# First half of the slot embeddings in two quarters, the second loaded behind x's first group and normalised on GpSimd

## The chip, the cores and the metric

The kernel runs on the 8 cores of one Trainium2 chip. Each core works on its own share and none waits for another. The metric is the device time in microseconds of the slowest core. Engines are called by their usual names: TensorE (PE in the profile, its weight loads PEld), VectorE (DVE), ScalarE (ACT), GpSimd (POOL), and SyncE (SP), which here only issues transfers.

## The reference, cut to what matters

One layer of x + 0.5 ffn(norm(x)), then attention, then the same feed-forward again. The change touches only what the first feed-forward needs before it can form its logits: both sides of `logits` are normalised, and the slot side is also scaled.

```python
x  = layernorm(x, norm_g, norm_b)                         # x: (4, 2048, 256)
se = layernorm(slot_embeds, slot_g, slot_b) * scale       # (16, 64, 256), 1024 slots
logits   = einsum("bnd,esd->bnes", x, se)
dispatch = softmax(logits, axis=1)
combine  = softmax(logits.reshape(B, N, -1), axis=-1)
slots    = einsum("bnd,bnes->besd", x, dispatch)
# 16 experts: gelu(slots Wg + bg) * (slots Wu + bu), times Wd, + bd
out      = einsum("bns,bso->bno", combine, eout)
```

## The kernel before

A core holds x as 16 tiles of 128 tokens in 4 groups (GT = 4 tiles each), and the 1024 slots as NSC = 8 tiles of 128. KD = 2 is the number of 128-wide pieces (k = 0, 1) of the 256 channels. HC = 4 is half of the slot tiles; a half of the slots is 512 columns once it is turned.

A product in float32 is made of three matmuls on parts: every operand is split in a high part (`emb_hi`, `xT_hi`) and a rest (`emb_lo`, `xT_lo`), and `three` issues high x high, high x low, low x high, each 128x128 by 128x512 (L1253 to L1255). So before the first logits a core must load, take statistics, normalise, turn on TensorE (transposes against `ident`), and split, both for the slots and for the first group of x.

All engines walk through one list, `plan()`, and each runs the functions that it has for a step, in that order. There is no scheduler: what stands earlier in the list is issued earlier on each engine's queue, and the engines wait for each other on semaphores. The setup, as it stands before:

- SP (`setup`): embeddings tiles 0-1, embeddings tiles 2-3, x tiles 0-1, x tiles 2-3 (256 KB each), embeddings tiles 4-7, x's second group (512 KB each), then the attention weights, the other groups of x, biases and the first expert weights. All go through one queue.
- Statistics of the slots (`slot_stats`, half h): VectorE takes BN_STATS of each tile (L748) and aggregates (L751); GpSimd forms variance + eps and its power -0.5 (L632, L634).
- `slot_norm`: VectorE forms the negated mean (L756); ScalarE normalises the four tiles of half 0 (L1037); in half 1 ScalarE takes two and VectorE two (L760).
- x's first group (`first_stats` L806, `token_stats` L818, L821, GpSimd L672, L674; `token_norm` VectorE L830, L835 for tiles 0-1 and ScalarE L1068 for tiles 2-3).
- `vectors` turns the small parameter vectors on TensorE (L1269, L1271) and VectorE copies them out (L725). That VectorE instruction stands ahead of the statistics of x tiles 2-3.
- `slot_transpose` turns four tiles of the embeddings (L1282), `token_transpose` those of x (L1306). `slot_weights` on VectorE applies gains and offsets out of PSUM (L769, 128x512). `setup_weights` splits: ScalarE `emb_hi` (L1056) and `xT_hi` (L1059), VectorE `emb_lo` (L782) and `xT_lo` (L785), in turns of slots and x for k = 0 and k = 1.
- Then come the logits u = 0 to 3 (slot tiles 0-3 with x's first group), each six matmuls, into banks 0 to 3. After u = 3 TensorE turns the second half of the embeddings. Meanwhile VectorE has gone through the second half's statistics, the row products of the first half (L798, L801), L756, L760, and the statistics of x's second group (L818, L821), and then takes the second half's `slot_weights`.
- `warm_up(n)` issues n idle transposes of `ident` (L1263).

Of the kernel before, what the change touches and what calls it, by code (L numbers as in the profile page):

```python
# [25 lines left out]
P = 128  # L26
# [31 lines left out]
FIRST = 4  # L58
EO_LO = D + 2
# [200 lines left out]
def plan():  # L260
    steps = [("setup", 0), ("slot_stats", 0, 0), ("warm_up", 0, 10), ("first_stats", 0), ("slot_norm", 0, 0), ("vectors", 0), ("warm_up", 0, 6), ("gains", 0)]
    steps += [("token_stats", 0, 0), ("shift_rows", 0), ("slot_transpose", 0, 0), ("token_norm", 0, 0), ("slot_weights", 0, 0), ("slot_weights", 0, 1)]
    steps += [("token_transpose", 0, 0), ("warm_up", 0, 4), ("first_parts", 0), ("shift_rows_out", 0), ("slot_stats", 0, 1), ("slot_shift", 0, 0)]
    steps += [("slot_norm", 0, 1), ("logit_out", 0, 0), ("logit_out", 0, 1), ("token_stats", 0, 1)]

    after = {3: [("slot_transpose", 0, 1)] + [("attention_weights", 0, n) for n in range(len(WA))] + [("setup_weights", 0, 1), ("logit_out", 0, 2), ("logit_out", 0, 3)]
# [16 lines left out]
def macaron_kernel(nc, prm, out):  # L283
# [129 lines left out]
    pick_step, su_neg_done = sem_set("pick_step su_neg_done")  # L413
    emb_rest_done, log_table = sem_set("emb_rest_done log_table")
# [65 lines left out]
    def _(sp):  # L480
# [69 lines left out]
        def set_aside(f):  # L550

            sp.wait_ge(emb_lo_done, 2 * KD)
# [60 lines left out]
    def _(pool):  # L613
# [15 lines left out]
        def slot_stats(f, h):  # L629
            half = slice(h * HC, (h + 1) * HC)  # L630
            pool.wait_ge(su_mv_done, (h + 1) * HC)
            pool.tensor_scalar(su_var[:, half], su_mv[:, half, 1], 1.0, EPS, ALU.mult, ALU.add).then_inc(su_var_done, 1)  # L632
            pool.wait_ge(su_var_done, h + 1)
            pool.tensor_tensor(su_rstd[:, half], su_var[:, half], minus_half[:, half], ALU.pow).then_inc(su_rstd_done, 1)  # L634
# [82 lines left out]
        each({"setup": setup, "slot_stats": slot_stats, "gains": slot_gains, "decay": decay, "setup_biases": setup_biases,  # L717
# [4 lines left out]
    def _(dve):  # L722
# [19 lines left out]
        def slot_stats(f, h):  # L742
            tiles = range(h * HC, (h + 1) * HC)
            dve.wait_ge(emb_loaded[2 * h], DMA)
            for t in tiles:
                if t == HC // 2:
                    dve.wait_ge(emb_loaded[1], DMA)
                dve.bn_stats(su_stats[:, t, :], emb[:, t, :]).then_inc(su_stats_done, 1)  # L748
            dve.wait_ge(su_stats_done, (h + 1) * HC)
            for t in tiles:  # L750
                dve.bn_aggr(su_mv[:, t, :], su_stats[:, t, :]).then_inc(su_mv_done, 1)  # L751

        def slot_norm(f, h):
            half = slice(h * HC, (h + 1) * HC)
            dve.wait_ge(su_rstd_done, h + 1)
            dve.scalar_tensor_tensor(out=su_neg[:, half], in0=su_mv[:, half, 0], scalar=-1.0, in1=su_rstd[:, half],  # L756
                                     op0=ALU.mult, op1=ALU.mult).then_inc(su_neg_done, 1)
            if h == 1:
# [4 lines left out]
        def slot_weights(f, n):  # L763
            h, k = divmod(n, KD)
            half = slice(h * HALF, (h + 1) * HALF)
            if n == 0:
                dve.wait_ge(gain_step, 3)
            dve.wait_ge(emb_tr, n + 1)
            dve.tensor_scalar(weights[:, k, half], bank[2 + n][:, :], gains[:, k:k + 1], offsets[:, k:k + 1],  # L769
                              ALU.mult, ALU.add).then_inc(slot_weights_done, 1)  # L770

        def setup_weights(f, h):

# [847 lines left out]
```

## Time and profile before

| what | us |
|---|---|
| median of 3 runs | 489.79 (489.75 to 490.79) |
| the profiled execution, its own time | 489.86 |
| its span on the slowest core, core 3 | 488.1 |
| spans of the 8 cores | 486.2 to 488.1 |
| TensorE busy in the span of core 3 | 471.9 (97%) |
| VectorE / ScalarE / GpSimd busy | 305.1 / 284.0 / 144.6 |

A span runs from the first to the last instruction of a core; the execution's own time is 1.8 us more than the longest span. In the chain that ended last TensorE holds 86% of the span. In the first slice of 12.2 us the page shows PE at 5 tenths, and at 8 or 9 tenths in nearly all others.

### The profile page before, as it was taken

The page shows a single profiled execution, that of the slowest core. Times are in us where ns is not written, and L with a number is a line of the kernel's source. Part 1 is how long each engine was busy: PE and PEld are TensorE (multiplying, and loading weights), DVE is VectorE, ACT ScalarE, POOL GpSimd, SP SyncE. Part 2 cuts the span into 40 slices and gives each one's busy share as a digit, 9 for nine tenths or more (in the row PEclk, how much of TensorE's full clock was granted, in tenths as well). Part 3 has the DMA queues.
Part 4 walks back from the last instruction along what each step waited for, and adds up shares of the span by engine and source line. Part 5 has one row for each costly group of instructions (what it writes and reads, how often), then busy time and mean ns, then how long its engine had stood idle before and what let it go on. Part 6 is the DMA issues. An engine that isn't in the chain of part 4 may idle for free.

```text
span 488.1 us, 7736 instructions; the slowest of 8 cores (486.2 to 488.1 us)
## 1 busy us (share of the span) xinstructions
PE 471.9 (97%) x2863; PEld 362.9 (74%) x2863; DVE 305.1 (63%) x573; ACT 284.0 (58%) x497; POOL 144.6 (30%) x190
## 2 busy tenths in 40 slices
PE   5899899999999999999999999999999999999996
PEld 4667788886666457999888988888888666564696
DVE  3998897854566383796447768766773345644243
ACT  3587595677677243971444445358667768735260
POOL 4204936863333000076002200010375433310000
PEclk9999999999999999999999999999999999999999
DMA  7970408005888995900001100150340269899502
GB/s 213 318 286 0 173 1 257 3 1 174 256 251 238 325 306 178 328 17 1 1 0 44 44 1 1 54 204 2 108 152 1 96 200 274 258 335 310 168 2 86
DMA packets 44153, 69.17 MB, mean 142 GB/s; under 512 B 2236, under 2 KB 26100, under 8 KB 43092
## 3 DMA queue, kind: packets, MB, share of 16 engines
q1 hardware_dynamic: 44096, 68.67, 44.0%
q8 instruction: 23, 0.38, 0.3%
q14 instruction: 14, 0.11, 0.1%
q10 hardware_dynamic: 20, 0.00, 0.0%
HBM read 62.38 MB, written 6.29 MB: 141 GB/s over the span
## 4 chain that ended last, share of the span: by engine, by line
PE 86%; DVE 5%; ACT 4%; DMA 1%; issue 1%; POOL 1%; SPq 0%
PE bank L1253 15%; PE bank L1255 14%; PE bank L1254 13%; PE bank L1420 10%; PE bank L1465 6%; PE bank L1345 5%; PE bank L1484 5%; PE bank L1485 5%; PE bank L1486 5%; PE bank L1449 2%; ACT lt L1168 2%; PE bank L1562 2%; DMA xn<-in_L_attn_x 1%; PE bank L1410 1%; PE bank L1552 1%
## 5 line engine op out<-in xcount | busy, mean ns | idle before, releaser
L686 POOL TENSOR_SCALAR xs_hi<-xn 128x256 fp32r<-128x256 f32 x64 | 41.5, 649 | 115.7 <-PE bank L1255 110.8
L878 DVE TENSOR_TENSOR ep_lo<-bank,ep_hi 128x512 fp32r<-128x512 f32 x64 | 44.1, 689 | 43.2 <-ACT ep_hi L1128 43.1
L1102 ACT ACTIVATE lt<-bank,slot_shift 128x512 f32<-128x512 f32 x64 | 43.7, 689 | 28.7 <-PE bank L1255 28.7
L1420 PE MATMUL bank<-w_gate_up,slots 128*64 128x512 f32 x256 | 58.0, 593 | 0.0
L1253 PE MATMUL bank<-ep_hi,xs_hi 128*128 128x512 f32 x128 | 55.8, 436 | 0.8 <-DVE ep_lo L878 0.3
L1253 PE MATMUL bank<-xT_hi,emb_hi 128*128 128x512 f32 x128 | 51.3, 400 | 4.2 <-ACT lt L1102 2.4
L1484 PE MATMUL bank<-eo,c_hi 128*128 128x258 f32 x192 | 54.8, 285 | 0.0
L1485 PE MATMUL bank<-eo,c_hi 128*128 128x256 f32 x192 | 54.1, 282 | 0.0
L1486 PE MATMUL bank<-eo,c_lo 128*128 128x258 f32 x192 | 54.0, 281 | 0.0
L1128 ACT ACTIVATE ep_hi<-bank 128x512 fp32r<-128x512 f32 x64 | 38.1, 595 | 24.7 <-PE bank L1345 24.6
L847 DVE TENSOR_REDUCE gmax<-lt 128x1 f32<-128x512 f32 x64 | 42.3, 679 | 15.0 <-ACT lt L1102 14.8
L688 POOL TENSOR_TENSOR xs_lo<-xn,xs_hi 128x256 fp32r<-128x256 f32 x64 | 49.5, 774 | 5.3
L1255 PE MATMUL bank<-ep_hi,xs_lo 128*128 128x512 f32 x128 | 50.5, 394 | 0.0
L1254 PE MATMUL bank<-ep_lo,xs_hi 128*128 128x512 f32 x128 | 50.2, 393 | 0.0
L1255 PE MATMUL bank<-xT_hi,emb_lo 128*128 128x512 f32 x128 | 50.0, 390 | 0.0
L1254 PE MATMUL bank<-xT_lo,emb_hi 128*128 128x512 f32 x128 | 49.9, 390 | 0.0
L1118 ACT ACTIVATE et<-lt,neg_max 128x512 f32<-128x512 f32 x64 | 46.0, 719 | 0.1
L1420 PEld LDWEIGHTS bank<-w_gate_up,slots 128*64 128x64 f32 x256 | 17.7, 136 | 29.9 <-issue 27.0
L1345 PE MATMUL bank<-ident,et 128*128 128x128 f32 x256 | 38.8, 274 | 0.0
L1345 PEld LDWEIGHTS bank<-ident,et 128*128 128x128 f32 x256 | 30.5, 140 | 10.8 <-issue 6.5
L905 DVE TENSOR_TENSOR gel<-gel,bank 128x512 f32<-128x512 f32 x16 | 11.0, 687 | 43.4 <-PE bank L1420 36.3
L1484 PEld LDWEIGHTS bank<-eo,c_hi 128*128 128x128 f32 x192 | 36.2, 189 | 1.5 <-issue 1.5
(181 smaller groups left out, 981.8 us busy)
## 6 DMA issues: line engine op xcount, KB each, us to landing
w_gate_up<-in_L_ffn_Wg SPq DMA_DIRECT2D x32, 512.0 KB, 7.2
w_gate_up<-in_L_ffn_Wu SPq DMA_DIRECT2D x32, 512.0 KB, 8.8
w_down<-in_L_ffn_Wd SPq DMA_DIRECT2D x32, 512.0 KB, 9.9
xres<-in_L_attn_x SPq DMA_DIRECT2D x4, 512.0 KB, 10.4
xn<-in_L_attn_x SPq DMA_DIRECT2D x3, 512.0 KB, 9.4
embedding_parts<-emb_hi SPq DMA_DIRECT2D x1, 1024.0 KB, 7.6
embedding_parts<-emb_lo SPq DMA_DIRECT2D x1, 1024.0 KB, 10.3
attention_weight_parts<-new_hi SPq DMA_DIRECT2D x1, 1024.0 KB, 4.4
```

The lines of the kernel that those rows point to most:

```text
L688: pool.tensor_tensor(xs_lo[n % 2][:, :], xn[:, t, :], rd(xs_hi[n % 2][:, :]), ALU.subtract).then_inc(xs_done, 1)
L878: dve.tensor_tensor(ep_lo[n % 2][:, :], v_banks[n % 2][:, :], rd(ep_hi[n % 2][:, :]), ALU.subtract).then_inc(e_lo_done, 1)
L1102: act.activation(lt[:, g, sc, :], logit_bank(f, u)[:, :], ACT.Identity, bias=slot_shift[:, sc:sc + 1]).then_inc(logit_out, 1)
L1118: act.activation(et[q % 2][:, c, :], lt[:, g, sc, :], ACT.Exp, bias=neg_max[:, sc:sc + 1], accum_out=gsum[:, sc, g:g + 1]).then_inc(exp_do ...
L1253: pe.matmul(to, a_hi, b_hi, start=start, stop=False)
L1254: pe.matmul(to, a_hi, b_lo, start=False, stop=False)
L1255: return pe.matmul(to, a_lo, b_hi, start=False, stop=stop)
L1345: mm = pe.transpose(v_banks[n % 2][:, c * P:(c + 1) * P], et[q % 2][:, c, t * P:(t + 1) * P], ident[:, :])
L1420: mm = pe.matmul(to[j * S:(j + 1) * S, :], slots[:, k, e * S:(e + 1) * S], w_gate_up[GU_PLACE[e]][:, half, k, :], start=False, stop=k == K ...
L1484: pe.matmul(y[:, 0:EO_LO], c_hi[g % 2][:, sc, tile], eo[:, sc, 0:EO_LO], start=sc == 0, stop=False)
L1485: pe.matmul(y[:, 0:D], c_hi[g % 2][:, sc, tile], eo[:, sc, EO_LO:EO_W], start=False, stop=False)
L1486: mm = pe.matmul(y[:, 0:EO_LO], c_lo[:, g, sc, tile], eo[:, sc, 0:EO_LO], start=False, stop=sc == NSC - 1)
```

## The change

The halves of the first half are told apart. `PARTS` names three parts of the embeddings: tiles 0-1, tiles 2-3, tiles 4-7 (called quarter 0, quarter 1 and the rest below).

- SP loads x's first group (two transfers) right behind quarter 0; quarter 1 comes after it.
- Statistics, gains, turning and splitting run by part. VectorE takes quarter 1's statistics behind those of x tiles 2-3; GpSimd normalises quarter 1's two tiles itself (a new `slot_norm`), where ScalarE did before.
- The split of quarter 0 and x's first group (`token_parts`, both k one behind the other) comes first, then quarter 1's `slot_weights`, `slot_high`, `slot_low`. The logits u = 0 and 1 need only quarter 0; u = 2 waits for quarter 1.
- Quarter 0 is turned into bank 2 (both k), quarter 1 into bank 5, the rest into banks 4 and 5. `warm_up(4)` is gone.

On SP, at the start, before (`emb` are the embeddings, `xn` x):

```order
L536 DMA emb<-in_L_ffn_slot_embeds 128x2x256 x2
L535 DMA xn<-in_L_attn_x 128x2x256 x2
L536 DMA emb<-in_L_ffn_slot_embeds 128x4x256
L537 DMA xn<-in_L_attn_x 128x4x256
```

and after:

```order
L547 DMA emb<-in_L_ffn_slot_embeds 128x2x256
L546 DMA xn<-in_L_attn_x 128x2x256 x2
L547 DMA emb<-in_L_ffn_slot_embeds 128x2x256
L547 DMA emb<-in_L_ffn_slot_embeds 128x4x256
L548 DMA xn<-in_L_attn_x 128x4x256
```

Both transfers of x's first group move up by one place, quarter 1 down by two; what follows keeps its place.

On VectorE, from the statistics of x tiles 2-3 to those of the embeddings' rest, before:

```order
L818 BN_STATS stats<-xn 128x6 x2
L821 BN_AGGR mv<-stats 128x2 x4
L830 SCALAR_TENSOR_TENSOR neg_mean<-mv,rstd 128x2
L835 TENSOR_SCALAR xn<-xn,mv,rstd 128x256 x2
L769 TENSOR_SCALAR weights<-bank,su_small 128x512 x2
L782 TENSOR_TENSOR emb_lo<-weights,emb_hi 128x512
L785 TENSOR_TENSOR xT_lo<-bank,xT_hi 128x512
L782 TENSOR_TENSOR emb_lo<-weights,emb_hi 128x512
L785 TENSOR_TENSOR xT_lo<-bank,xT_hi 128x512
L748 BN_STATS su_stats<-emb 128x6 x4
```

and after:

```order
L826 BN_STATS stats<-xn 128x6 x2
L829 BN_AGGR mv<-stats 128x2 x4
L764 BN_STATS su_stats<-emb 128x6 x2
L767 BN_AGGR su_mv<-su_stats 128x2 x2
L838 SCALAR_TENSOR_TENSOR neg_mean<-mv,rstd 128x2
L843 TENSOR_SCALAR xn<-xn,mv,rstd 128x256 x2
L786 TENSOR_SCALAR weights<-bank,su_small 128x256 x2
L794 TENSOR_TENSOR emb_lo<-weights,emb_hi 128x256 x2
L850 TENSOR_TENSOR xT_lo<-bank,xT_hi 128x512 x2
L786 TENSOR_SCALAR weights<-bank,su_small 128x256 x2
L794 TENSOR_TENSOR emb_lo<-weights,emb_hi 128x256 x2
L764 BN_STATS su_stats<-emb 128x6 x4
```

Quarter 1's statistics now stand between the aggregates of x and `neg_mean`, and six instructions of 512 columns have become four of 256, two of 512 and four of 256.

On GpSimd, from the gains to the variance of the embeddings' rest, after (before, the `emb` rows and the first pair of `su_var` and `su_rstd` are not there):

```order
L690 TENSOR_SCALAR var_eps<-mv 128x4
L692 TENSOR_TENSOR rstd<-var_eps,minus_half 128x4
L643 TENSOR_SCALAR su_var<-su_mv 128x2
L645 TENSOR_TENSOR su_rstd<-su_var,minus_half 128x2
L651 TENSOR_SCALAR emb<-emb,su_mv,su_rstd 128x256 x2
L643 TENSOR_SCALAR su_var<-su_mv 128x4
```

Behind x's `rstd` GpSimd now has four more instructions, of which the last two write quarter 1's normalised tiles.

The core of the diff:

```diff
+PARTS = ((0, HC // 2), (HC // 2, HC), (HC, NSC))
...
-    steps += [("token_stats", 0, 0), ("shift_rows", 0), ("slot_transpose", 0, 0), ("token_norm", 0, 0), ("slot_weights", 0, 0), ("slot_weights", 0, 1)]
-    steps += [("token_transpose", 0, 0), ("warm_up", 0, 4), ("first_parts", 0), ("shift_rows_out", 0), ("slot_stats", 0, 1), ("slot_shift", 0, 0)]
-    steps += [("slot_norm", 0, 1), ("logit_out", 0, 0), ("logit_out", 0, 1), ("token_stats", 0, 1)]
+    steps += [("token_stats", 0, 0), ("slot_stats", 0, 1), ("shift_rows", 0), ("slot_transpose", 0, 0), ("token_norm", 0, 0), ("slot_weights", 0, 0), ("slot_norm", 0, 1)]
+    steps += [("token_transpose", 0, 0), ("slot_transpose", 0, 1), ("slot_high", 0, 0), ("slot_low", 0, 0), ("token_parts", 0, 0),
+              ("slot_weights", 0, 1), ("slot_high", 0, 1), ("slot_low", 0, 1), ("shift_rows_out", 0), ("slot_stats", 0, 2), ("slot_shift", 0, 0)]
+    steps += [("slot_norm", 0, 2), ("logit_out", 0, 0), ("logit_out", 0, 1), ("token_stats", 0, 1)]
...
+    def slot_cols(i):
+        return slice(PARTS[i][0] * P, PARTS[i][1] * P)
+
+    def turned(i, k):
+
+        return bank[4 + k][:, :] if i == 2 else bank[(2, 5)[i]][:, k * D:(k + 1) * D]
...
-            for i, part in enumerate((slice(0, HC // 2), slice(HC // 2, HC), slice(HC, NSC))):
-                if i == 2:
+            for i, (begin, end) in enumerate(PARTS):
+                part = slice(begin, end)
+                if i == 1:
...
+        def slot_norm(f, i):
+            if i == 1:
+                pool.wait_ge(su_rstd_done, 2)
+                for t in range(*PARTS[1]):
+                    pool.tensor_scalar(emb[:, t, :], emb[:, t, :], su_mv[:, t, 0:1], su_rstd[:, t:t + 1],
+                                       ALU.subtract, ALU.mult).then_inc(emb_mid_done, 1)
...
+        def slot_weights(f, i):
+            if i == 0:
                 dve.wait_ge(gain_step, 3)
...
+            for k in range(KD):
+                dve.wait_ge(emb_tr, i + 1 if i < 2 else 3 + k)
+                dve.tensor_scalar(weights[:, k, slot_cols(i)], turned(i, k), gains[:, k:k + 1], offsets[:, k:k + 1],
+                                  ALU.mult, ALU.add).then_inc(slot_weights_done, 1)
+
+        def slot_low(f, i):
+            cols = slot_cols(i)
+            for k in range(KD):
+                dve.wait_ge(slot_weights_done, i * KD + k + 1)
+                dve.wait_ge(emb_hi_done, i * KD + k + 1)
+                dve.tensor_tensor(emb_lo[:, k, cols], weights[:, k, cols], rd(emb_hi[:, k, cols]), ALU.subtract).then_inc(emb_lo_done, 1)
...
+        def slot_high(f, i):
+            cols = slot_cols(i)
+            for k in range(KD):
+                act.wait_ge(slot_weights_done, i * KD + k + 1)
+                act.activation(emb_hi[:, k, cols], weights[:, k, cols], ACT.Copy).then_inc(emb_hi_done, 1)
...
-                if f == 0 and u in (0, HC):
-                    pe.wait_ge(emb_lo_done, (KD if u else 0) + k + 1)
+                if f == 0 and u in (0, HC // 2, HC):
+                    pe.wait_ge(emb_lo_done, (0, HC // 2, HC).index(u) * KD + k + 1)
```

## Rows read from the trace of the kernel before

**Rows 1.** Spans and mean granted TensorE clock, by core.

```profile
core 1: 487.9 us, clock 0.998
core 2: 486.2 us, clock 1.000
core 3: 488.1 us, clock 0.999
core 7: 486.9 us, clock 1.000
```

**Rows 2.** Core 3, chain that ended last, 0 to 26 us: start, us, what.

```profile
2.29 6.94 DMA xn<-in_L_attn_x
...
10.79 1.03 POOL rstd L674
...
16.62 1.32 DVE su_stats L748 x4
...
22.47 1.43 DVE weights L769 x2
...
23.92 0.63 ACT emb_hi L1056
```

**Rows 3.** Core 3, timeline, 7 to 17 us: start, us, engine line operation out<-in.

```profile
7.34 0.35 PE L1271 MATMUL bank<-ident,scalars 1*128 1x1 f32 x2
...
7.55 0.75 DVE L806 BATCH_NORM_STATS2 stats<-xn 128x6 f32<-128x256 f32 x2 [1.13 <-DMA xn<-in_L_attn_x]
...
11.83 0.16 DVE L830 SCALAR_TENSOR_TENSOR neg_mean<-mv,rstd 128x2 f32<-128x2 f32 x1 [1.42 <-POOL rstd L674]
...
12.03 1.10 ACT L1068 ACTIVATE xn<-xn,neg_mean,rstd 128x256 f32<-128x256 f32 x2 [1.55 <-DVE neg_mean L830]
12.56 1.52 DVE L769 TENSOR_SCALAR weights<-bank,su_small 128x512 f32<-128x512 f32 x2
...
13.27 1.07 PE L1306 MATMUL bank<-ident,xn 128*128 128x128 f32 x8 [0.71 <-ACT xn L1068]
...
16.54 1.40 DVE L748 BATCH_NORM_STATS2 su_stats<-emb 128x6 f32<-128x256 f32 x4
```

**Rows 4.** Cores 1, 2 and 7, timelines: last wait for x, and neg_mean.

```profile
9.35 0.75 DVE L818 BATCH_NORM_STATS2 stats<-xn 128x6 f32<-128x256 f32 x2 [1.46 <-DMA xn<-in_L_attn_x]
11.94 0.16 DVE L830 SCALAR_TENSOR_TENSOR neg_mean<-mv,rstd 128x2 f32<-128x2 f32 x1 [1.42 <-POOL rstd L674]
...
10.53 0.16 DVE L830 SCALAR_TENSOR_TENSOR neg_mean<-mv,rstd 128x2 f32<-128x2 f32 x1 [1.44 <-POOL rstd L674]
...
8.27 0.17 DVE L725 TENSOR_SCALAR vectors<-bank 128x10 f32<-128x10 f32 x1 [0.44 <-PE bank L1271]
10.95 0.16 DVE L830 SCALAR_TENSOR_TENSOR neg_mean<-mv,rstd 128x2 f32<-128x2 f32 x1 [1.44 <-POOL rstd L674]
```

**Rows 5.** Core 3, timeline, 20 to 23 us: the second half is turned.

```profile
20.13 1.10 ACT L1037 ACTIVATE emb<-emb,su_neg,su_rstd 128x256 f32<-128x256 f32 x2 [3.95 <-DVE su_neg L756]
...
21.66 1.03 PE L1282 MATMUL bank<-ident,emb 128*128 128x128 f32 x8
```

**Rows 6.** Core 3, timelines: GpSimd on one tile, and VectorE beside a GpSimd instruction.

```profile
58.01 2.05 DVE L864 TENSOR_TENSOR over<-lt 128x1024 f32<-128x1024 f32 x1
...
61.17 1.21 DVE L864 TENSOR_TENSOR over<-over,lt 128x1024 f32<-128x1024 f32 x1
...
74.02 0.40 POOL L686 TENSOR_SCALAR xs_hi<-xn 128x256 fp32r<-128x256 f32 x1 [8.23 <-PE bank L1255]
```

**Rows 7.** Core 3, 0 to 60 us, groups of instructions by shape: busy us, mean ns.

```profile
L769 DVE TENSOR_SCALAR weights<-bank,su_small 128x512 f32<-128x512 f32 x4 | 3.0, 798 | 0.0
...
L782 DVE TENSOR_TENSOR emb_lo<-weights,emb_hi 128x512 fp32r<-128x512 f32 x4 | 2.8, 689 | 0.1
...
L1056 ACT ACTIVATE emb_hi<-weights 128x512 fp32r<-128x512 f32 x4 | 2.5, 630 | 1.2 <-DVE weights L769 1.1
...
L1075 ACT ACTIVATE shift_rows<-bank 128x256 f32<-128x256 f32 x1 | 0.4, 386 | 0.0
```

More of the change, by code:

```diff
@@ L740, in decay, with slot_stats, slot_norm @@
             dve.tensor_scalar(zcol[:, 4:5], zcol[:, 5:6], -1.0, None, ALU.mult).then_inc(z_step, 1)
[L742 to L747, printed above, removed]
+        def slot_stats(f, i):
+            begin, end = PARTS[i]
+            dve.wait_ge(emb_loaded[i], DMA)
+            for t in range(begin, end):
                 dve.bn_stats(su_stats[:, t, :], emb[:, t, :]).then_inc(su_stats_done, 1)
-            dve.wait_ge(su_stats_done, (h + 1) * HC)
-            for t in tiles:
+            dve.wait_ge(su_stats_done, end)
+            for t in range(begin, end):
                 dve.bn_aggr(su_mv[:, t, :], su_stats[:, t, :]).then_inc(su_mv_done, 1)
[L753 to L756, printed above, removed]
+        def slot_norm(f, i):
+            if i == 1:
+                return
+            part = slice(*PARTS[i])
+            dve.wait_ge(su_rstd_done, i + 1)
+            dve.scalar_tensor_tensor(out=su_neg[:, part], in0=su_mv[:, part, 0], scalar=-1.0, in1=su_rstd[:, part],
                                      op0=ALU.mult, op1=ALU.mult).then_inc(su_neg_done, 1)
-            if h == 1:
+            if i == 2:
                 for t in range(NSC - HC // 2, NSC):
@@ L1032, in setup, with slot_norm @@
                            ACT.Copy).then_inc(picks_done, 1)
-        def slot_norm(f, h):
-            act.wait_ge(su_neg_done, h + 1)
-            for t in range(h * HC, (h + 1) * HC if h == 0 else NSC - HC // 2):
+        def slot_norm(f, i):
+            if i == 1:
+                return
+            begin = PARTS[i][0]
+            act.wait_ge(su_neg_done, 1 if i == 0 else 2)
+            for t in range(begin, begin + HC // 2):
                 act.activation(emb[:, t, :], emb[:, t, :], ACT.Identity, bias=su_neg[:, t:t + 1], scale=su_rstd[:, t:t + 1]).then_inc(emb_done, 1)
@@ L1272, in spread_vectors, with slot_transpose @@
             mm.then_inc(vectors_tr, 1)
-        def slot_transpose(f, h):
+        def slot_transpose(f, i):
+            begin, end = PARTS[i]
             pe.wait_ge(const_done, 3)
-            pe.wait_ge(emb_done, HC + h * HC // 2)
-            if h == 1:
+            if i == 0:
+                pe.wait_ge(emb_done, HC // 2)
+            elif i == 1:
+                pe.wait_ge(emb_mid_done, HC // 2)
+            else:
+                pe.wait_ge(emb_done, HC)
                 pe.wait_ge(emb_rest_done, HC // 2)
@@ L1280, in slot_transpose @@
             for k in range(KD):
-                for j in range(HC):
-                    mm = pe.transpose(bank[2 + h * KD + k][:, j * P:(j + 1) * P], emb[:, h * HC + j, k * P:(k + 1) * P], ident[:, :])
+                for t in range(begin, end):
+                    mm = pe.transpose(turned(i, k)[:, (t - begin) * P:(t - begin + 1) * P], emb[:, t, k * P:(k + 1) * P], ident[:, :])
+                if i == 2:
+                    mm.then_inc(emb_tr, 1)
+            if i < 2:
                 mm.then_inc(emb_tr, 1)
```

60 lines of the change are left out of this document (16 added, 44 removed).

## The prediction, made before the changed kernel ran

> **What bounds the kernel now.** I read the spans by core first [rows 1]. The four cores shown end between 486.2 and 488.1 us, and the metric is the slowest. Next comes the chain that ended last on the slowest, core 3 [rows 2]. Its first 26 us are not TensorE's. It waits for the transfer of x tiles 2-3, which lands at 2.29 + 6.94 = 9.23 us, then runs over statistics and GpSimd's power (until 11.82) into VectorE, and stays with VectorE until 23.9, where ScalarE's emb_hi takes over. TensorE does not set the pace there, although it works beside it.
>
> The second thing to see is how much of a late start reaches the end. I take the start of neg_mean, the first VectorE instruction behind x's statistics, as the mark, and call it T. It is 11.83, 11.94, 10.53 and 10.95 us on cores 3, 1, 2 and 7 [rows 3, 4]. Span minus T is 476.27, 475.96, 475.67 and 475.95 us [rows 1, 3, 4]. T differs by 1.4 us between the cores and the remainder by 0.6, so what T loses or wins comes out at the end nearly one for one. The forecast is therefore two terms for each core, the move of T and the change of VectorE's path behind T, and then the slowest core.
>
> **Term 1, T moves up.** Now x tiles 2-3 are the fourth transfer, and T follows its landing by 11.83 - 9.23 = 2.6 us [rows 2, 3], on core 1 by 11.94 - 9.35 = 2.59 [rows 4]. In the change they are the third, which today is x tiles 0-1 and lands by 7.55 on core 3 [rows 3]. But VectorE's copy of the small vectors stands ahead of these statistics and waits for TensorE: on core 7 it ran at 8.27 after a wait for L1271 [rows 4], so just behind it. On core 3 that pair of L1271 runs from 7.34 for 0.35 us [rows 3], so core 3 can copy at about 7.73 at the earliest and start the statistics at about 7.8; T becomes 7.8 + 2.6 = 10.4, a gain of 1.4 us. Core 7 already sits on that copy: its statistics follow at 8.35, T stays 10.95, a gain of 0. Core 2, with T at 10.53, was fed at 7.9 and can gain 0.8 at most. Core 1 would come to about 10.1 by x alone.
>
> A new instruction group stands in front of T on VectorE: quarter 1's statistics, two BN_STATS (0.75, as x's pair at 7.55 [rows 3]) and two aggregates (about 0.2, an estimate: T's 2.6 us holds 0.76 of stats and 1.03 of power, and the rest is aggregates, variance and gaps). They need 0.97 us from the landing of the fourth transfer, today 9.23 and 9.35: they end at 10.2 and 10.3. On core 3 that is hidden under GpSimd's power; on core 1 it takes 0.2 of the gain, T = 10.3, a gain of 1.6. GpSimd's added variance and power for quarter 1 stand behind x's, so they cannot delay T.
>
> **Term 2, VectorE's path behind T gets longer.** Today it takes from T to the statistics of the second half 16.54 - 11.83 = 4.71 us [rows 3], almost without a gap. First the price of half-width instructions. Length grows by 0.26 us for 256 columns: 128x1024 takes 1.21 [rows 6], 128x512 takes 0.689 [rows 7]. So 128x256 costs about 0.798 - 0.26 = 0.54 for weights and 0.43 for emb_lo on VectorE, and between 0.386 (from PSUM) and 0.63 less some 0.2, so 0.42, for emb_hi on ScalarE [rows 7]. Two instructions of 256 thus last longer than one of 512, by 0.28 and 0.17 alone, of which about 0.1 each overlaps with the neighbour: four extra pairs come to 0.5 us.
>
> The rest is waiting. I laid it out after T. x's norms until 0.8; quarter 0's weights 0.73 to 1.73. ScalarE is busy with x tiles 2-3 until 1.30 (12.03 + 1.10 [rows 3]), so emb_hi ends at 1.72 and 2.19 and emb_lo runs at 1.82 and 2.29, to 2.72. TensorE turns x from 1.44 (13.27 [rows 3]), its first four are ready near 2.2, xT_hi ends at 2.82, and xT_lo runs 2.9 to 4.15. Quarter 1's weights follow to 5.1, its emb_hi ends at 5.56, emb_lo at 6.1, and the rest's statistics start at 6.0. That is 1.3 us more than 4.71. In the old order slots and x took turns, and each engine had the other k to work on; in the new one VectorE waits for ScalarE four times, 0.1 to 0.2 us each.
>
> GpSimd adds a little. Behind T it has variance and power (1.03 [rows 2]) and two tiles of 128x256 at 0.40 each [rows 6], so it writes quarter 1 from about 1.45 to 2.3, exactly while VectorE wants emb_lo, which reads two operands from SBUF. The rows say that such a pair does not run side by side: an instruction of VectorE that takes 1.21 took 2.05 beside a GpSimd instruction [rows 6]. Bounds: 0 if the waits of the layout above absorb it, 0.8 if both emb_lo wait for a whole tile; I take 0.1, since xT_lo waits for ScalarE until 2.9 anyway and there are only 0.2 us of delay to pass on. The Trainium skill, in "SBUF — State Buffer", section "Who interferes with whom", states the same as a lock: whichever of the two starts first holds the shared port for its whole instruction, and the other blocks fully. By that rule alone, with GpSimd first twice, the term would be 0.8 and the forecast 0.7 us higher.
>
> GpSimd is done at 2.3 to 2.7, TensorE's four transposes of quarter 1 (half of 1.07 [rows 3]) end before 3.6, and its weights are not wanted before 4.1: no wait. Term 2 is +1.4 us. Its bounds are +0.8 (short instructions overlap and nothing waits) and +2.2 (full blocking by GpSimd).
>
> **What goes on TensorE is hidden.** Today u = 0 to 3 end where the transposes begin, 21.66 [rows 5]. In the change the logits start some 2 us earlier and TensorE then waits for the rest's normalised tiles, which ScalarE finishes 20.13 + 1.10 = 21.23 today [rows 5] and, at T - 1.4 and path + 1.4, again near 21.2 on core 3. Its next customer, VectorE's weights for the second half, starts at 22.4 today [rows 2] because VectorE is not free before. So the earlier logits buy a stall of about 1.9 us on TensorE and nothing at the end. The removed warm_up(4) ran where TensorE had no work and costs nothing. Nor does ScalarE's lost pair of norms help: it stood under waiting for x. SP issues the same transfers, and from the fifth on in the same place.
>
> **The sum.** Core 3: 488.1 - 1.4 + 1.4 = 488.1. Core 1: 487.9 - 1.6 + 1.4 = 487.7. Core 2: 486.2 - 0.8 + 1.4 = 486.8. Core 7: 486.9 - 0 + 1.4 = 488.3, now the slowest. The longest span goes from 488.1 to 488.3, so 0.2 us on the profiled execution's 489.86, which is 0.07 above the median of 489.79. I say 490.0 us. With term 2 at its bounds core 7 ends at 487.7 or 489.1, so the time at 489.5 or 490.9, since it stays 1.8 us above the longest span; with a copy of the vectors that waits 0.3 us less on the core that is then slowest, the case reaches from 489.2 to 490.9.
>
> **Rivals.** First, the shorter path to x comes through whole, because the small instructions overlap better than I lay out and term 2 is near 0. For it speaks that the sum of work on VectorE barely changes; against it that the old path had no gaps to give. Then core 7 is at 486.9 and core 3 at 486.7, so 488.7 us, faster by 0.2%.
>
> Second, slower: quarter 1 lands late, and VectorE, which works in order, holds neg_mean behind its statistics. This decides from a landing of T - 0.97, so 9.4 us for a T of 10.4, and from there each 0.1 us costs 0.1. The fourth transfer landed at 9.35 on core 1 and, worked back from T - 2.6, at 7.9 or earlier on core 2: a spread of 1.4. If it lands at 10.4 on a slow core, T is 11.4, and core 3's span is 488.1 - 0.4 + 1.4 = 489.1, so 490.9 us.
>
> Third, the change does not do what it says: the transfers share one queue's bandwidth, and x tiles 2-3 come no earlier than 9.2. Then T stays at 11.83 and term 2 is paid in full, 489.5 of span and 491.3 us. Against it stand the landings one behind the other today, 7.55 and 9.23 [rows 2, 3].
>
> **How the numbers follow.** Compared with the kernel before, 0.2% (1.0 us) is about what a measurement of this kernel can tell from no change. The forecast, gain of T and longer path nearly cancelling, has 0.70; the first rival 0.10; the second 0.12; the third 0.08. Faster is 0.10, the two slower rivals make 0.20, and 0.70 remains within 0.2%. The range from 489.0 to 491.0 takes in the forecast's own 489.2 to 490.9 and the second rival, and leaves out the third and most of the first.
>
> **What would show it.** In the profile after, neg_mean near 10.4 on a core that had 11.8, and unmoved on a core that waited for L1271; the rest's first BN_STATS about 6.1 us behind neg_mean instead of 4.7; TensorE idle for more than 1 us ahead of the transposes of the rest; VectorE's weights for the rest still near 22.4. I am wrong if that distance behind neg_mean is under 5.3 or over 7, if quarter 1's statistics end after GpSimd's power, or if span minus T no longer moves by the same amount as the distance.

## The result, and the profile after

| | before | after |
|---|---|---|
| median | 490.12 of 8 runs (489.75 to 490.79) | 491.62 of 7 runs (491.48 to 492.29) |
| lowest | 489.75 | 491.48 |
| profiled execution, its own time | 489.86 | 491.62 |
| longest span | 488.1 (core 3) | 489.9 (core 4) |
| ratio of the times | | 1.0032, interval 1.0023 to 1.0042 |

The change makes the kernel slower by 0.3%. The time of 491.62 lies above the forecast of 490.0 and above its range, 489.0 to 491.0. In some executions, here (an eighth one after, 555.95) and in the experiments, two or more cores ran with a granted clock near 0.94 (in a few lower still); they are left out, whole executions from the times and those cores from the traces.

The spans after, by core. Core 7, which the forecast had as the slowest at 488.3, ended at 489.2, and core 4 at 489.9 [rows 1 has those of before].

```profile
core 0: 488.6 us, clock 0.999
core 2: 488.4 us, clock 0.999
core 3: 488.8 us, clock 1.000
core 4: 489.9 us, clock 0.991
core 7: 489.2 us, clock 1.000
```

The timeline of core 0 after (start, us, engine, line), the stretch that answers to [rows 3]:

```profile
7.88 0.17 DVE L743 TENSOR_SCALAR vectors<-bank 128x10 f32<-128x10 f32 x1 [1.40 <-PE bank L1274]
7.96 0.74 DVE L826 BATCH_NORM_STATS2 stats<-xn 128x6 f32<-128x256 f32 x2
...
10.57 0.16 DVE L838 SCALAR_TENSOR_TENSOR neg_mean<-mv,rstd 128x2 f32<-128x2 f32 x1 [0.53 <-POOL rstd L692]
...
11.71 2.64 POOL L651 TENSOR_SCALAR emb<-emb,su_mv,su_rstd 128x256 f32<-128x256 f32 x2
...
12.00 1.06 PE L1317 MATMUL bank<-ident,xn 128*128 128x128 f32 x8 [1.27 <-ACT xn L1071]
...
12.38 0.88 DVE L794 TENSOR_TENSOR emb_lo<-weights,emb_hi 128x256 fp32r<-128x256 f32 x2
...
13.29 1.29 DVE L850 TENSOR_TENSOR xT_lo<-bank,xT_hi 128x512 fp32r<-128x512 f32 x2
...
14.50 0.63 PE L1290 MATMUL bank<-ident,emb 128*128 128x128 f32 x4 [1.43 <-POOL emb L651]
...
15.16 0.99 DVE L786 TENSOR_SCALAR weights<-bank,su_small 128x256 f32<-128x256 f32 x2 [0.58 <-PE bank L1290]
...
17.05 1.40 DVE L764 BATCH_NORM_STATS2 su_stats<-emb 128x6 f32<-128x256 f32 x4
```

T, the start of neg_mean, is 10.57. The rest's statistics start at 17.05, so the path behind T is 6.48 us; before it was 4.71 [rows 3]. The line that was not in the forecast is GpSimd's: the pair of tiles took 2.64 us instead of 0.80. It ends at 14.35, TensorE turns quarter 1 from 14.50, and VectorE, done with xT_lo at 14.58, stands idle for 0.58 us until 15.16.

Cores 3, 4, 5 and 7 have a path of 6.95 to 6.97. There TensorE did transposes in almost twice the time. Core 3 after:

```profile
11.73 1.94 PE L1317 MATMUL bank<-ident,xn 128*128 128x128 f32 x8 [0.82 <-ACT xn L1071]
14.24 1.09 PE L1290 MATMUL bank<-ident,emb 128*128 128x128 f32 x4 [0.57 <-POOL emb L651]
```

Eight took 1.94 us against 1.06 on core 0, four took 1.09 against 0.63; cores 5 and 7 show the same. The 0.46 us come from the four of quarter 1: they start at T + 3.94, as on core 0 (T + 3.93), and end 0.46 later. On core 4 x's eight were quick (1.06) and only quarter 1's four slow (1.09), and its path is as long. There the granted clock itself fell. Its stretches (length, busy us by engine, then the clock, DMA share and GB/s):

```profile
11.00:13.00 2.00, 0.53 (x5) 0.56 (x6) 1.86 (x6) 1.73 (x4) 1.72 (x4) 1.00 1.08 343
13.00:15.00 2.00, 0.56 (x6) 0.35 (x4) 1.94 (x4) 1.22 (x3) 1.83 (x2) 0.65 1.05 363
15.00:17.00 2.00, 2.00 (x7) 1.81 (x8) 0.95 (x3) 0.32 (x1) 0.00 (x0) 0.50 1.07 368
17.00:19.00 2.00, 2.00 (x6) 1.52 (x6) 1.87 (x7) 1.15 (x5) 0.00 (x0) 0.50 1.10 276
```

TensorE was busy 0.53 and 0.56 us of the first two stretches of 2 us, and from 15 to 19 us it ran at 0.50, the level of 1.2 GHz, under its own logits.

A last piece lies far from the change. On every core 0.35 us are lost at about 348 us (346 before), in the second layer's dispatch. VectorE on core 0, before and after:

```profile
346.25 0.17 DVE L871 TENSOR_REDUCE neg_max<-gmax 128x4 f32<-128x16 f32 x1
346.33 0.68 DVE L878 TENSOR_TENSOR ep_lo<-bank,ep_hi 128x512 fp32r<-128x512 f32 x1
```

```profile
347.99 0.17 DVE L879 TENSOR_REDUCE neg_max<-gmax 128x4 f32<-128x16 f32 x1
348.42 0.69 DVE L886 TENSOR_TENSOR ep_lo<-bank,ep_hi 128x512 fp32r<-128x512 f32 x1 [0.26 <-PE bank L1258]
```

The same two instructions start 0.08 us apart before and 0.43 apart after. The releaser named there is an inference and not the cause: before, ep_lo started at 346.33, while the matmul in that place ran until 346.60.

These are means over the 8 cores of rows like those above (the columns add up to the span; "weights" is the first `slot_weights` of the rest):

| mean us | T | T to the rest's statistics | to its weights | to the end | span |
|---|---|---|---|---|---|
| before | 11.27 | 4.78 | 5.85 | 465.32 | 487.22 |
| after | 10.58 | 6.73 | 5.89 | 465.72 | 488.91 |
| difference | -0.69 | +1.95 | +0.04 | +0.40 | +1.69 |

Core 4 has T + 0.18, path + 2.25, 0.29 for its slow stretch, and + 0.48: from 486.7 to 489.9.

### The profile page after: what moved, and what is told of

Same layout as the page of the kernel before. It is cut to its first block, busy times and chain, and to the rows that moved or that the text cites. A ratio compares the mean times of both kernels' runs of the same rounds, so it can differ in the third digit from the quotient of the medians.

```text
span 489.9 us, 7739 instructions; the slowest of 8 cores (488.2 to 489.9 us)
## 1 busy us (share of the span) xinstructions
PE 472.8 (97%) x2859; PEld 364.1 (74%) x2859; DVE 305.4 (62%) x577; ACT 283.3 (58%) x497; POOL 147.8 (30%) x194
## 4 chain that ended last, share of the span: by engine, by line
PE 89%; ACT 4%; DVE 3%; DMA 1%; issue 1%; POOL 1%; SPq 0%
PE bank L1256 15%; PE bank L1258 14%; PE bank L1257 14%; PE bank L1431 10%; PE bank L1476 6%; PE bank L1356 5%; PE bank L1495 5%; PE bank L1496 5%; PE bank L1497 5%; PE bank L1460 2%; ACT lt L1171 2%; PE bank L1573 1%; PE bank L1421 1%; DMA xn<-in_L_attn_x 1%; PE bank L1563 1%
## 5 line engine op out<-in xcount | busy, mean ns | idle before, releaser
L1256 PE MATMUL bank<-xT_hi,emb_hi 128*128 128x512 f32 x128 | 52.3, 408 | 2.8 <-ACT lt L1105 2.2
## 6 DMA issues: line engine op xcount, KB each, us to landing
w_down<-in_L_ffn_Wd SPq DMA_DIRECT2D x32, 512.0 KB, 10.4
```

Of the source, the lines that this page charges most:

```text
L1256: pe.matmul(to, a_hi, b_hi, start=start, stop=False)
```

## The experiments

T, path and the rest mean the same as above; "gap" is the 0.26 us ahead of ep_lo.

**One column instead of 256.** GpSimd's two tiles with their work taken away.

```diff
-                    pool.tensor_scalar(emb[:, t, :], emb[:, t, :], su_mv[:, t, 0:1], ...
+                    pool.tensor_scalar(emb[:, t, 0:1], emb[:, t, 0:1], su_mv[:, t, 0:1], ...
```

> Edit: GpSimd's two instructions on quarter 1 work on one column instead of 256; their order and semaphores stay. The normalising of these two tiles is left out. Theory A (GpSimd's tiles at 1.23 and 1.42 us, not 0.40, hold quarter 1's transposes and with them VectorE's weights): the distance from neg_mean to the first BN_STATS of the rest falls from 6.5 us to about 6.0 on a core with warm transposes, quarter 1's transposes start at about 3 us behind neg_mean instead of 3.9, and the time falls 0.4 to 0.6 us below the changed kernel's, to about 491.1. Theory B (the wait is for VectorE's and ScalarE's own hand-overs): the distance stays at 6.4 or more and the time at 491.6.

The row of its two instructions on core 4 (min/median/max ns):

```profile
L651 POOL TENSOR_SCALAR emb<-emb,su_mv,su_rstd x2: 367/375/383, 11.0 to 11.4; 128x1 f32<-128x1 f32 x2
```

The path is 5.82 on the cores with quick transposes, 0.67 less than in the change, and quarter 1 is turned at T + 2.33 instead of T + 3.93. On core 5, where the transposes were slow, it is 6.53. So GpSimd's work on the tiles is worth 0.67 us of the path where transposes are quick, and 0.42 where they are slow in both kernels; without it the layout of the prediction (6.1) is even beaten by 0.3. What does not grow with the columns of a tile costs 0.37 us. One execution counts for the time, 491.45: the gain of the path cannot be seen in it.

**Constants instead of columns.**

```diff
-                    pool.tensor_scalar(emb[:, t, :], emb[:, t, :], su_mv[:, t, 0:1], su_rstd[:, t:t + 1],
+                    pool.tensor_scalar(emb[:, t, :], emb[:, t, :], 0.0, 16.0,
```

> Edit to the changed kernel: GpSimd's two instructions on quarter 1 work on the whole tile, but with two constants in place of the mean and 1/deviation columns; these two tiles are thus scaled, not normalised. Theory F (the price of 1.23 us comes with the two per-partition columns as operands): 0.40 us a tile, as xs_hi takes with constants. Theory G (it comes with working in place on a float32 tile or with the two operations): 1.2 us, as now.

```profile
L651 POOL TENSOR_SCALAR emb<-emb x2: 1080/1210/1341, 11.4 to 12.6; 128x256 f32<-128x256 f32 x2
```

Still 1.08 and 1.34 us. Here the column operands explain 0.15 and 0.08, no more. The path was 6.79 on all cores, quarter 1's transposes being slow on each, and the one time that counts 491.56.

**Multiply and add, with constants.** The operations of the splits, 0.40 us there [rows 6], in the place of the two tiles.

```diff
-                                       ALU.subtract, ALU.mult).then_inc(emb_mid_done, 1)
+                                       ALU.mult, ALU.add).then_inc(emb_mid_done, 1)
```

> GpSimd's two tiles of quarter 1 are multiplied by 16 and zero is added (multiply, add, two constants, 256 columns, in place); they are scaled and not normalised, so the output is another one. Theory F (the price hangs on the pair of operations: subtract and multiply took 1080 to 1419 ns for these tiles, with columns and with constants, while multiply and add with constants took 400 ns on the splits): a tile takes 0.35 to 0.45 us, quarter 1's transposes start at T + 2.4 instead of T + 3.9, and from T (the start of the x statistics' closing step) to the first statistics of the rest takes 5.8 instead of 6.5 us on the cores with the short x transposes. Theory H (the price is that of the engine beside a VectorE that works out of SBUF at that moment, whatever the operation): the tiles stay at 1.1 to 1.4 us, quarter 1's transposes at T + 3.7 to 3.9, the path at 6.5.

```profile
L651 POOL TENSOR_SCALAR emb<-emb x2: 404/404/404, 11.8 to 12.3; 128x256 f32<-128x256 f32 x2
```

Exactly the price that the prediction used, in the very place where subtract and multiply took 1.23 and 1.42. The path is 5.82 on five cores, the same as with one column; on the three with slow transposes 6.53. The first tile starts at T + 1.12, as in the change (T + 1.14), so there the pair of operations makes the difference, not the neighbourhood. The one time that counts is 490.75.

**Multiply and add with columns, the whole computation.** VectorE forms minus mean times deviation's reciprocal for quarter 1 as well.

```diff
-                pool.wait_ge(su_rstd_done, 2)
+                pool.wait_ge(su_neg_done, 2)
-                    pool.tensor_scalar(emb[:, t, :], emb[:, t, :], su_mv[:, t, 0:1], su_rstd[:, t:t + 1],
-                                       ALU.subtract, ALU.mult).then_inc(emb_mid_done, 1)
+                    pool.tensor_scalar(emb[:, t, :], emb[:, t, :], su_rstd[:, t:t + 1], su_neg[:, t:t + 1],
+                                       ALU.mult, ALU.add).then_inc(emb_mid_done, 1)
```

> The whole computation. Quarter 1 on GpSimd as embeddings times reciprocal deviation plus (minus mean times reciprocal deviation): multiply, add, with columns; VectorE makes that product for quarter 1 too, one instruction of 0.06 to 0.09 us ahead of GpSimd's first tile. Theory F: tiles of 0.4 us, the first at T + 1.3, quarter 1's transposes at T + 2.5, the path 6.0 us, so 0.5 us less than the changed kernel and about 491.2; with the instruction added ahead of the layers the 0.26 us gap in the second layer may go too, then 490.8. Theory H: tiles of 1.2 to 1.4 us, path 6.6, time 491.7.

```profile
L651 POOL TENSOR_SCALAR emb<-emb,su_rstd,su_neg x2: 707/744/780, 12.7 to 13.4; 128x256 f32<-128x256 f32 x2
```

Neither price came: 0.78 and 0.71 us, between the two. GpSimd's first tile starts only at T + 1.9, behind VectorE's new product, so quarter 1's transposes start at T + 3.51, and they were slow on seven cores: path 6.53 there, 6.20 on the eighth. The gap was gone on all cores. The two times that count are 490.62 and 491.10, too few for an interval.

**Quarter 1 normalised on VectorE**, behind quarter 0's weights; GpSimd's `slot_norm` is gone.

```diff
+                dve.wait_ge(su_rstd_done, 2)
+                for t in range(*PARTS[1]):
+                    dve.tensor_scalar(emb[:, t, :], emb[:, t, :], su_mv[:, t, 0:1], su_rstd[:, t:t + 1],
+                                      ALU.subtract, ALU.mult).then_inc(emb_mid_done, 1)
```

> Edit to the changed kernel: quarter 1's two tiles are normalised on VectorE, at the same step, instead of on GpSimd (VectorE's tile takes 0.41). Theory A: quarter 1 is turned before it is wanted, VectorE pays 0.65 us for the two tiles and loses the 0.5 us of waiting: neg_mean to the rest's BN_STATS 6.2 to 6.5 us instead of 6.5, time 491.3 to 491.7. Theory B (GpSimd's duration does not matter): the 0.65 us come on top, 7.1 us and 492.2.

and once more, with times:

> The changed kernel with quarter 1 normalised on VectorE, once more, now timed. Theory G (GpSimd's two tiles cost the path 0.46 us: 6.03 there against 6.49) with the gap in the second layer gone (0.35): 490.9, a ratio of 1.0017 to the kernel before. If only slower x transposes and the clock cost the time, and not the tiles, it stays at 491.6, a ratio of 1.003.

VectorE on core 0 of the second, with T at 10.45:

```profile
12.09 0.73 DVE L766 TENSOR_SCALAR emb<-emb,su_mv,su_rstd 128x256 f32<-128x256 f32 x2
...
14.60 0.98 DVE L783 TENSOR_SCALAR weights<-bank,su_small 128x256 f32<-128x256 f32 x2
...
16.48 0.75 DVE L757 BATCH_NORM_STATS2 su_stats<-emb 128x6 f32<-128x256 f32 x2
```

The pair costs VectorE 0.73 us, and the path is 6.03 where transposes are quick and 6.53 where they are slow, in both runs. The times, 490.06 to 491.16, give 1.0012 of before (1.0001 to 1.0022). That is some 0.9 us less than the change, which fits the 0.46 of the path and, since the gap was gone here too, 0.4 at the end. GpSimd was a worse home for this work than the engine on the path itself.

**Eight idle transposes ahead of x's.**

```diff
-    steps += [("token_transpose", 0, 0), ...
+    steps += [("warm_up", 0, 8), ("token_transpose", 0, 0), ...
```

> Edit to the changed kernel: eight idle transposes on TensorE between quarter 0's transposes and x's, where it waits. In the changed kernel's profile cores 3, 5 and 7 have x's transposes at 0.21 us apart instead of 0.11 and xT_lo 0.46 us later, and core 4 runs from 13.7 to 20.5 us at half the granted clock. Theory C (TensorE has become too idle there since quarter 0 has only four transposes and warm_up(4) is gone): all eight cores at 6.5 us from neg_mean to the rest's BN_STATS, no core under 0.995 of mean clock, time 0.3 to 0.6 us below the changed kernel's, 491.1 to 491.3. Theory D (the slow transposes have another cause, they also come in the kernel before on cores 5 and 6): the same spread of 6.5 and 6.96 as now, time 491.6.

```profile
10.82 1.17 PE L1266 MATMUL bank<-ident 128*128 128x128 f32 x8
11.85 1.06 PE L1317 MATMUL bank<-ident,xn 128*128 128x128 f32 x8
14.36 0.63 PE L1290 MATMUL bank<-ident,emb 128*128 128x128 f32 x4 [1.44 <-POOL emb L651]
```

On core 4 and four of the five others that count both groups are quick (1.06 and 0.63 us) and the path is 6.49. On core 1, where T was late at 11.80, it is 6.79: there the eight idle transposes were slow themselves (1.91 us) and held x's back until T + 2.11. With work on TensorE just ahead of x's transposes quarter 1's were quick on all six, and the 0.46 us gone. The time shows no gain: the one that counts is 492.16, and in the profiled execution core 1, with its late T, had a span of 490.0.

**The old load order under the new path.**

```diff
-                if i == 1:
+                if i == 2:
```

> Edit to the changed kernel: only SP's order goes back, quarter 1 again ahead of x's first group. Theory A (the load order moves neg_mean and the rest of the change lengthens the path behind it, and the two are independent): neg_mean at 10.5 to 11.9 us over the cores as in the kernel before, 6.5 to 7.0 us behind it to the rest's BN_STATS, so a time 0.8 to 1.2 us above the changed kernel's, 492.5 to 492.9. Rival H (the path is long only because quarter 1 comes late, its statistics and GpSimd's second power being in the way): 5.5 us behind neg_mean and 491.5.

T is 11.46 on average (10.58 in the change) and the path 6.95 on all eight cores, every transpose slow. The time is 1.0051 of before (1.0035 to 1.0067), 492.29 to 492.65. Of the difference of the mean spans, 490.1 against 488.9, 0.9 us are T and 0.2 the slow transposes. So the new load order is worth 0.9 us under the new path, and the path, at + 1.95, loses more.

**The vectors' copy later.** x tiles 2-3 are given their statistics ahead of `vectors`, `gains` and the rest of that chain.

```diff
-    ... ("slot_norm", 0, 0), ("vectors", 0), ("warm_up", 0, 6), ("gains", 0)]
-    steps += [("token_stats", 0, 0), ("slot_stats", 0, 1), ...
+    ... ("slot_norm", 0, 0)]
+    steps += [("token_stats", 0, 0), ("vectors", 0), ("warm_up", 0, 6), ("gains", 0), ("slot_stats", 0, 1), ...
```

> Edit to the changed kernel: the copy of the small vectors and the gains stand behind x's statistics on VectorE and GpSimd, and the transposes of the shift rows behind quarter 1's. Theory V (in the changed kernel neg_mean follows the vectors' copy by 2.7 us on every core, 7.2 to 9.1 us, so the small transfers and not x set it): neg_mean follows x tiles 2-3 by 2.6 us, 9.6 to 10.6 us, the latest core about 0.5 us earlier than now, or 0.97 behind quarter 1's landing where that is later; time 491.1 to 491.4. Rival W (x lands no earlier than the copy runs): neg_mean as now, 10.2 to 11.1, time 491.6.

T moves up to 9.97 on average, and the path grows to 7.98. On GpSimd the gains now stand behind x's power and ahead of quarter 1's, so its tiles start at T + 2.3, and VectorE waits 1.55 us for them. The ratio is 1.0056 (1.0039 to 1.0072). The step was moved for VectorE's sake, and its instructions on GpSimd came to stand in front of the work on the path. The rows of its two tiles on core 0:

```profile
L651 POOL TENSOR_SCALAR emb<-emb,su_mv,su_rstd x2: 1212/1348/1484, 12.5 to 14.0; 128x256 f32<-128x256 f32 x2
```

The second, 1.21 us, ran beside VectorE's xT_lo alone, which reads PSUM. That is what the tile cost without a VectorE instruction on two SBUF operands beside it.

**All three edits together**: norm on VectorE, vectors later, eight idle transposes.

> The changed kernel with three edits: quarter 1 normalised on VectorE, the vectors' copy later as in the run above, and eight idle transposes ahead of x's. It also has two more instructions on VectorE, so the gap of 0.26 us in the second layer goes. Expected by the sum of the single runs: 6.1 us from neg_mean to the rest's BN_STATS on every core, neg_mean 9.7 to 10.6, spans behind it 471.3, so 487.1 to 487.9 for the cores and a time of 489.6 or somewhat more: level with the kernel before, 1.5 to 2 us under the changed one. If it stays above 490.8, a cost is left that the single runs do not show.

1.0008 of before (0.9996 to 1.0021), 490.01 to 490.87: level with the kernel before and about 1.1 us better than the change. T is 10.17 on average, and there is no gap. The path of 6.81 is longer than the 6.1 expected: the gains stand ahead of quarter 1's power on GpSimd here too, and VectorE waits for it before it can normalise (0.36 us on core 0). How much each edit brings was not taken apart.

**Six memsets at the head of VectorE's stream, in the kernel before**, and then **two in the changed kernel**, to find what the gap hangs on.

```diff
+        for i in range(6):
+            dve.memset(sums[:, i:i + 1], 0.0)
```

> Edit to the kernel before: six one-column memsets at the start of VectorE's program, while it waits for the first load; nothing else. In the changed kernel the second layer's dispatch has, on every core, a gap of 0.26 us on VectorE ahead of one ep_lo (raw position 571 of its program) that costs 0.35 us to the end; in the kernel before that instruction has position 565 and no gap. Theory P (the gap hangs on the position of the instruction in VectorE's stream): this kernel shows the gap and its spans behind the rest's weights are 465.6 instead of 465.3, so +0.3 us in time. Theory Q (it comes from something else of the change, for example a phase between engines): no gap, time as before within 0.1 us.

> The changed kernel with two one-column memsets at the start of VectorE's stream, which nobody waits for. Theory P (the 0.35 us that all cores lose after the 22nd microsecond hang on where the second layer's instructions stand in VectorE's stream; six memsets ahead of the kernel before brought that gap, the version with two normalisations on VectorE lost it): the gap comes and goes with the count; with two more it is gone, from the rest's weights to the end of the span takes 465.2 to 465.4 instead of 465.6 to 465.8 us, and the time is 491.3. Rival (the gap comes from the early stages' own times): it stays, 465.7, and the time is 491.7.

VectorE on core 4, the kernel before with six, and on core 0, the changed one with two:

```profile
347.21 0.17 DVE L873 TENSOR_REDUCE neg_max<-gmax 128x4 f32<-128x16 f32 x1
347.64 0.69 DVE L880 TENSOR_TENSOR ep_lo<-bank,ep_hi 128x512 fp32r<-128x512 f32 x1 [0.26 <-PE bank L1257]
```

```profile
347.82 0.17 DVE L881 TENSOR_REDUCE neg_max<-gmax 128x4 f32<-128x16 f32 x1
347.91 0.68 DVE L888 TENSOR_TENSOR ep_lo<-bank,ep_hi 128x512 fp32r<-128x512 f32 x1
```

The kernel before gets the gap, the changed one loses it, both without any change of work. From the rest's weights to the end the changed kernel takes 465.3 us with the two memsets, against 465.7 without, and the kernel before 465.65 with its six, against 465.32. In the times neither can be seen. The changed kernel took 491.05 to 492.43, a ratio of 1.0032 (1.0020 to 1.0044) as without the memsets, and the two times of the kernel before that count are 490.09 and 490.12, where 0.3 us more was expected. Executions differ by more than 0.35 us through the core on which T is late.

Over all the kernels the rule is sharp. Counted with VectorE's semaphore instructions, which the rows above leave out, this ep_lo is the 566th record of VectorE before, the 572nd in the change and in the kernel before with six memsets, also with one column, constants, multiply and add with constants, idle transposes, the old load order and vectors later: gap each time. It is the 573rd in the kernel with multiply and add with columns, and the 574th with the norm on VectorE, with all three edits, and with two memsets: no gap each time.

## Why the prediction was wrong, point by point

**What reaches the end: held in the start-up, with one leak behind it.** In the table of means T and the path enter the span one for one; 0.40 us more is lost at the end, which no term held. It is the gap and hangs on how many instructions stand ahead in VectorE's stream. I summed instructions by what they do and not by what they shift.

Of the three signs of being wrong two stayed silent: the distance behind neg_mean was 6.48 to 6.97 (limits 5.3 and 7), and quarter 1's statistics ended ahead of GpSimd's power (10.04 and 10.54 on core 0). The limit of 7 was so wide that the missed wait fitted in. The third showed: span minus T grew by 2.38 in the means, the distance by 1.95. VectorE's weights for the rest, said to stay near 22.4 on core 3, started at 23.1.

**Term 1: right in mechanism and nearly in size.** Core 3 went from 11.83 to 10.30 (forecast 10.4), core 1 from 11.94 to 10.24 (10.3), core 7 from 10.95 to 10.65 (unchanged). Core 2 gained 0.18, where the sum took 0.8: like core 7 it sat on the copy of the vectors already, which ran at 7.86 before, 2.67 ahead of its T.

```profile
7.86 0.16 DVE L725 TENSOR_SCALAR vectors<-bank 128x10 f32<-128x10 f32 x1
```

That the four gains average 0.93, where 0.95 was said, is in part luck, too much on core 2 and too little on core 7. On seven cores T follows the copy by 2.69 us, as the bound on that copy said; on core 4 it follows a landing at 8.42. The old load order under the new path loses 0.9 us, so it is the order that brings this. The two rivals on a late landing did not happen.

**Term 2: the failed step.** "two tiles of 128x256 at 0.40 each" and, resting on it, "its weights are not wanted before 4.1: no wait". The tiles took 1.23 and 1.42, quarter 1's weights started at T + 4.59 on core 0, and 0.58 us of VectorE idle entered the path. On cores with quick transposes the path grew by 1.78, of which 1.11 is left when the tiles are quick and 0.67 is this step; with slow transposes it grew by 2.25, past the bound of + 2.2. The row for 0.40 was a multiply and add by constants; the tile of the change subtracts and multiplies by columns. The four runs that changed operands, operations and columns show which part matters:

| GpSimd, 128x256 float32 | ns of the two tiles |
|---|---|
| multiply, add, constants | 404, 404 |
| multiply, add, columns | 780, 707 |
| subtract, multiply, constants | 1080, 1341 |
| subtract, multiply, columns (the change) | 1229, 1419 |
| the same on one column | 383, 367 |

Even for the row that I took, the trace of before showed more than 0.40. The answer for that line on core 3 (min/median/max), and one dear case with its neighbour:

```profile
L686 POOL TENSOR_SCALAR xs_hi<-xn x64: 404/406/1522, 61.4 to 429.3; 128x256 fp32r<-128x256 f32 x64
```

```profile
63.44 1.52 POOL L686 TENSOR_SCALAR xs_hi<-xn 128x256 fp32r<-128x256 f32 x1
```

```profile
63.49 1.21 DVE L864 TENSOR_TENSOR over<-over,lt 128x1024 f32<-128x1024 f32 x1
```

With 1.52 as the upper bound of a tile, quarter 1's weights could have started as late as T + 5.0 (T + 1.15 for the first tile, as it came, two tiles, 0.13 to the transposes, 0.66 for these), 0.9 us later than laid out, and the upper end of the case would have stood at 491.8 instead of 490.9, past the time that came.

The rest of the layout was sound. The tile instructions of 256 columns took 0.54 (weights), 0.43 (emb_lo) and 0.42 (emb_hi, 0.87 for two), as estimated, and with a 404 ns tile the path is 4.71 + 1.11, below the forecast's + 1.4, so its other waits were laid out 0.3 too long.

In "GPSIMD Engine Reference" the Trainium skill, in section 7, "Performance pitfalls for Q7 kernels", prices a chain of dependent float32 operations at 4 cycles for each element; with the 1.2 GHz of the page's section 1 that is by estimate 0.85 us for 256. The runs agree with that size for subtract and multiply, 1.21 less the 0.37 of one column being 0.84, but not for multiply and add with constants, where 0.40 less the same 0.37 is 0.03. No run here shows why.

**The port: small, as said, but it works both ways.** The prediction took 0.1 for VectorE being held by GpSimd, after a row of 1.21 that took 2.05 beside GpSimd [rows 6]. That is half of the picture. GpSimd ran beside the 1.21 as well, but there VectorE started first (61.17), and it was GpSimd's split that grew, from 0.40 to 1.29. Core 3 before, the neighbours of the two rows:

```profile
56.34 2.64 POOL L654 TENSOR_TENSOR raw_bias<-raw_bias,bias_rows 16x1280 f32<-16x1280 f32 x1
```

```profile
61.36 1.29 POOL L686 TENSOR_SCALAR xs_hi<-xn 128x256 fp32r<-128x256 f32 x1 [0.19 <-POOL bias_rows L656]
```

In both cases the later one lost most of what the other had left: 0.84 of 0.97 us, and 0.89 of 1.02. In the start-up of the change it lost less. On core 0 the two emb_lo started at 12.38 inside GpSimd's tile of 11.71 to 12.94 and took no longer than usual, 0.88 for the pair. GpSimd's tile was the longer one where emb_lo was already running as it began: 1.42 for the second tile, and in the kernel with the vectors later 1.48 against 1.21 for the tile with no emb_lo beside it. With multiply and add by columns VectorE paid. Its pair of emb_lo took 1.12 there, on core 0:

```profile
12.28 1.12 DVE L792 TENSOR_TENSOR emb_lo<-weights,emb_hi 128x256 fp32r<-128x256 f32 x2
```

By the rule of "SBUF — State Buffer", "Who interferes with whom" in the Trainium skill, the later of the two blocks fully, so the first emb_lo would have waited until 12.94. The two rows of the dispatch come near that. The trace of the change does not show it; at a meeting one side lost 0.2 to 0.3 us, or neither did, not the whole of the other's instruction. What makes the difference was not tried.

**"The removed warm_up(4) ran where TensorE had no work and costs nothing": not shown either way.** Slow transposes, for which the prediction had no price, cost the path 0.46 us on half of the cores, 0.24 on average, and 0.71 (6.53 against 5.82) where GpSimd is quick. With eight idle transposes ahead of x's they were gone on nearly all cores. But that is another place: warm_up(4) stood behind x's transposes, so it cannot have quickened those, and before, with it, two cores of eight had x's slow as well, at 0.29 us. Whether four idle ones there would quicken quarter 1's was not tried, nor what halving the transposes ahead of x's does. How the quick and the slow transposes differ inside the chip stays open too: on core 3 the granted clock reads 1.00 over both slow groups, on core 4 it had fallen.

**TensorE's stall: hidden, as said.** On core 1 TensorE was busy 1.74 of the 3 us from 19 to 22, and the rest's weights start 5.85 behind its statistics, before and after alike.

**The rivals.** None was the case that came. The first, that the small instructions overlap and the path is near 0, was far off. The case that came, GpSimd late for quarter 1, stood inside the forecast as "no wait" and had neither a chance nor a price, though everything behind quarter 1 hung on that one row. Between the longest span as forecast, 488.3, and as measured, 489.9, lie 1.6 us. Core 7 shows 0.9 of them: path + 2.25 instead of + 1.4, T 0.30 better, the end + 0.35 (forecast 488.3, measured 489.2); the other 0.7 is core 4, with T late and TensorE at half clock. So GpSimd's tiles (0.67 us of the path, 0.42 where transposes are slow) are one of three costs that the forecast lacked, beside the slow transposes (up to 0.46) and the gap (0.4).

## What to carry to other kernels

Price an instruction on GpSimd by a row with the same pair of operations and the same kind of operands, and look at that row's spread, not at one instance; a factor of three lay between two kinds of one instruction. Work handed to an idle engine is free only while its end lies ahead of the first customer, so write down that margin and ask what eats it: here 0.5 us by the prediction's own layout (3.6 against 4.1), and the two tiles took 1.8 us more than laid out. Where a change adds or removes a few instructions early, compare the far stages of the trace as well, because an instruction's place in the stream cost 0.35 us there.

## What the runs showed of the hardware

- A GpSimd instruction over 128x256 float32 cost 0.40, 0.7 to 0.8 or 1.1 to 1.2 us by its operations and operands, and up to 1.5 with VectorE's emb_lo beside it; subtract and multiply on a single column still cost 0.37.
- Where GpSimd and a VectorE instruction with two SBUF operands met, the tile grew by 0.2 to 0.3 us, or VectorE's pair did, or neither; in the first dispatch a 0.40 us split took up to 1.52, and a VectorE instruction 2.05 instead of 1.21.
- VectorE lost 0.35 us (0.26 of it idle) ahead of one instruction exactly when it was the 572nd record of the engine (the change and 7 other kernels), and never at 566, 573 or 574 (5 kernels). The Trainium skill, in "Runtime: NRT & Kernel Launch", "Instruction fetch mechanics", says that an engine's instructions are refilled in blocks of 256 and that crossing a block is mostly hidden. A place fixed in the stream would fit such a crossing, but no run here shows that it is one, and 572 by this count is no multiple of 256.
- TensorE's 128x128 transposes came 0.11 or 0.22 us apart, mostly for a whole group, and on cores 0 and 3 the granted clock was 1.00 in both cases. With idle transposes right ahead they came 0.11 apart on five of six cores.
